# Nested flag branches, a reordered first chunk and a per-tile last output in an eight-chunk attention and feed-forward kernel

**Trace summary.** How to read it: one execution, slowest core, us unless ns; L and a number is a source line. 1 busy time by engine, 2 the same in 40 slices (tenths; PEclk the granted TensorE clock), 3 DMA queues, 4 the chain that set the end, 5 groups by cost and what they waited for, 6 DMA issues and landing times.

```text
span 801.0 us, 10953 instructions
## 1 busy us (share of the span) xinstructions
PE 784.6 (98%) x4110; PEld 671.4 (84%) x4110; DVE 462.0 (58%) x1153; ACT 322.9 (40%) x501; POOL 110.8 (14%) x132
## 2 busy tenths in 40 slices
PE   8889999999999999999999999999999999999996
PEld 7777888888888888888888888888888888888885
DVE  4876455754658446673467644675455753656234
ACT  4663623536134361444524353252632536134120
POOL 5635010200103001120012000120010200102000
PEclk9999999999999999999999999999999999999998
DMA  9700000100001000010000100000000100000000
GB/s 343 295 29 0 2 1 1 53 0 1 1 1 53 0 0 0 0 52 0 0 0 0 52 0 0 0 28 24 0 0 0 52 0 0 0 0 27 0 1 29
DMA packets 10666, 20.97 MB, mean 26 GB/s; under 512 B 656, under 2 KB 8976, under 8 KB 9232
## 3 DMA queue, kind: packets, MB, share of 16 engines
q1 hardware_dynamic: 9936, 19.92, 6.7%
q10 hardware_dynamic: 704, 0.67, 0.3%
HBM read 16.40 MB, written 4.19 MB: 26 GB/s over the span
## 4 chain that ended last, share of the span: by engine, by line
PE 94%; DVE 3%; issue 1%; ACT 0%; DMA 0%; POOL 0%; POOLq 0%; DVEq 0%
PE main L1029 58%; PE main L998 13%; PE side L908 4%; PE side L906 4%; PE side L907 4%; PE side L1046 4%; PE main L1046 3%; PE side L928 1%; PE side L971 1%; DVE hid_lo L588 1%; DVE gated L655 0%; PE side L1131 0%; DMA x_tok<-in_x 0%; PE main L1207 0%; PE side L1164 0%
## 5 line engine op out<-in xcount | busy, mean ns | idle before, releaser
L1029 PE MATMUL main<-hid_hi,w 128*128 128x512 f32 x1024 | 402.1, 393 | 2.5 <-ACT hid_hi L436 2.1
L1029 PE MATMUL main<-hid_lo,w 128*128 128x512 f32 x1024 | 400.0, 391 | 0.0
L1029 PEld LDWEIGHTS main<-hid_hi,w 128*128 128x128 f32 x1024 | 193.0, 188 | 41.9 <-issue 3.1
L1029 PEld LDWEIGHTS main<-hid_lo,w 128*128 128x128 f32 x1024 | 193.0, 188 | 38.8
L445 ACT ACTIVATE hid_new<-main,scales 128x512 f32<-128x512 f32 x128 | 88.1, 689 | 323.9 <-PE main L1029 323.5
L672 DVE CAST hid_hi<-hid_new 128x512 fp32r<-128x512 f32 x128 | 55.9, 437 | 251.0 <-ACT hid_new L445 250.5
L588 DVE TENSOR_TENSOR hid_lo<-hid_new,hid_hi 128x512 fp32r<-128x512 f32 x128 | 91.8, 717 | 4.4
L998 PE MATMUL main<-fT_lo,w 128*128 128x512 f32 x224 | 87.2, 389 | 0.0
L998 PE MATMUL main<-fT_hi,w 128*128 128x512 f32 x224 | 87.2, 389 | 0.0
L420 ACT ACTIVATE gated<-main,scales 128x512 f32<-128x512 f32 x56 | 38.6, 690 | 78.3 <-PE main L998 78.3
L338 POOL TENSOR_TENSOR att_rstd<-att_var_eps,neg_half 128x2 f32<-128x2 f32 x16 | 11.0, 689 | 322.8 <-DVE att_var_eps L704 322.8
(11 more groups left out here) (149 smaller groups left out, 1051.5 us busy)
## 6 DMA issues: line engine op xcount, KB each, us to landing
w_raw<-in_h SPq DMA_DIRECT2D x8, 1024.0 KB, 19.2
x_tok<-in_x SPq DMA_DIRECT2D x7, 512.0 KB, 3.7
out<-y_tok SPq DMA_DIRECT2D x7, 512.0 KB, 2.9
w_raw<-in_w SPq DMA_DIRECT2D x3, 1024.0 KB, 10.5
out<-y_tok SPq DMA_DIRECT2D x2, 256.0 KB, 2.3
x_tok<-in_x ACTq DMA_DIRECT2D x1, 256.0 KB, 3.8
x_tok<-in_x SPq DMA_DIRECT2D x1, 256.0 KB, 3.5
dense_raw<-in_ov SPq DMA_DIRECT2D x1, 256.0 KB, 4.2
```

The costliest lines, as they stand in the source:

```text
L1029: last = pe.matmul(main[o % 4][:, :], w_tile(f"h{n}", k, o * P, P), x, start=start, stop=stop)
```

**Timings so far.**

| what | us |
|---|---|
| median of 3 runs (lowest, highest) | 804.02 (802.94, 804.33) |
| profiled execution's own time | 802.8 |
| its span | 801.0 |
| PE busy, share of the span | 784.6, 98% |
| DVE, ACT, POOL busy | 462.0, 322.9, 110.8 |
| one chunk in the loop, first to first | 96.3 |

**Task.**

```python
x = x + _layernorm(_L0_attn_ref(_layernorm(x), qk, ov))   # causal softmax(x qk x^T / 16) x ov
h = silu(f @ w1.T * s1) * (f @ w2.T * s2)                  # f = _layernorm(x), 1024 hidden
h = gelu(h @ h1.T * t1)
h = gelu(h @ h2.T * t2)
x = x + _layernorm(h @ w3.T * s3)
```

**Patch.** The three branches are nested, so that the code for rounded weights follows itself without a jump over an `Else`. In chunk 0's attention ScalarE computes `sum_eps` (was VectorE), the values of tile 3 are multiplied later and into another bank, copies and low-bit sums have another order, the first norm of half 0 goes ahead of half 1's moments, and GpSimd rounds piece 2 after the first root. `shifts(0)` goes behind the layer. Chunk 1's norm is applied one tile earlier; the third flag's sum and flag come after chunk 1's transposes, and GpSimd rounds h2 and w3 only after `xT_lo`. The last chunk's output is centred and finished tile by tile, its last hidden tile is multiplied last for tiles 0 and 1, and it is stored in three parts, the last issued by ScalarE.

```diff
 # TensorE
+            read_flag(pe, low_any, 0)
             with pe.If_eq(low_any, 0):
                 first_layer_0(False)
+                read_flag(pe, low_any, 1)
+                with pe.If_eq(low_any, 0):
+                    first_to_scores(False)
+                    read_flag(pe, low_any, 2)
+                    with pe.If_eq(low_any, 0):
+                        other_chunks(False)
+                    with pe.Else():
+                        other_chunks(True)
+                with pe.Else():
+                    first_to_scores(True)
+                    other_chunks(True)
             with pe.Else():
                 first_layer_0(True)
-            read_flag(pe, low_any, 1)
-            with pe.If_eq(low_any, 0):
-                first_to_scores(False)
...
 # chunk 0 attention, TensorE
                 first_attend(1)
-                first_values(3)
                 first_scores(2)
                 first_scores(3)
                 first_probs_transposed(2)
+                first_values(3)
                 first_attend(2)
...
 # ScalarE
+            def first_sum_eps(h):
+                act.wait_ge(probs_set, 2 * h + 2)
+                half = slice(2 * h, 2 * h + 2)
+                act.activation(sum_eps[:, half], row_sum[:, half], ACT.Square, scale=EPS ** 0.5
+                               ).then_inc(sum_eps_set, 1)
...
                 softmax_first(1)
+                first_sum_eps(0)
                 copy(half_of(qT0, 1), two(side[1]), q_psum, 2, qT0_set, scale=SCORE_SCALE)
+                copy(v0[:, 2 * D:3 * D], side[3][:, 0:D], v0_psum, 2, v0_set[1])
                 sum_low(2)
-                copy(v0[:, 2 * D:4 * D], side[3][:, :], v_psum, 2, v0_set[1])
                 sum_low(3)
...
+                if isinstance(f, int) and f == 0:
+                    set_flag(2)          # after xT_hi; before it was ahead of body(0, 1)
                 h(1, 4)
...
 # VectorE, chunk 0
-                dve.scalar_tensor_tensor(sum_eps[:, half], row_sum[:, half], EPS, row_sum[:, half],
-                                         ALU.mult, ALU.mult).then_inc(sum_eps_set, 1)
+                if not isinstance(a, int) or a > 0:
+                    dve.scalar_tensor_tensor(sum_eps[:, half], row_sum[:, half], EPS, row_sum[:, half],
+                                             ALU.mult, ALU.mult).then_inc(sum_eps_set, 1)
...
 # VectorE, last chunk
+            def centre_out(f, j):
+                dve.wait_ge(ff_read, TT * f + j + 1)
+                dve.bn_stats(stats["out"][:, 6 * j:6 * j + 6], y_tile(j)).then_inc(stats_set["out"], 1)
+                dve.wait_ge(stats_set["out"], TT * f + j + 1)
+                dve.tensor_copy(wait_here[0:1, 1:2], wait_here[0:1, 0:1])
+                dve.bn_aggr(moments["out"][:, 2 * j:2 * j + 2],
+                            stats["out"][:, 6 * j:6 * j + 6]).then_inc(moments_set["out"], 1)
+                dve.wait_ge(moments_set["out"], TT * f + j + 1)
+                dve.tensor_scalar(var_eps["out"][:, j:j + 1], moments["out"][:, 2 * j + 1:2 * j + 2],
+                                  EPS, None, ALU.add).then_inc(var_eps_set["out"], 1)
+                dve.tensor_scalar(y_tile(j), y_tile(j), moments["out"][:, 2 * j:2 * j + 1], None,
+                                  ALU.subtract).then_inc(normed["out"], 1)
+            def finish_out(f, j):
+                dve.wait_ge(normed["out"], TT * f + j + 1)
+                dve.wait_ge(rstd_set["out"], 2 * f + j + 1)
+                dve.scalar_tensor_tensor(y_tile(j), y_tile(j), rstd["out"][:, j:j + 1],
+                                         col(resid, j, D), ALU.mult, ALU.add).then_inc(out_set, 1)
...
+                    for j in range(TT):
+                        read_out(f, j)
+                        centre_out(f, j)
+                        if j > 0:
+                            finish_out(f, j - 1)
+                    finish_out(f, TT - 1)
...
 # GpSimd
-                        pool.wait_ge(normed["x"], TT * a + TT)
+                        pool.wait_ge(xT_lo_set, DT)
                         for n in FLAG_PIECES[2]:
                             round_piece(n)
...
 # TensorE
+                    pe.wait_ge(low_flag_set, 3)            # in queries(0)
...
+                for some in (range(HT - 1), range(HT - 1, HT)):
+                    for j in (0, 1):
+                        last_layer(f, j, full, some)
+                for j in (2, 3):
                     last_layer(f, j, full)
...
 # stores of the last chunk
-            store(CHUNKS - 1, parts=2)
+            store(sp, CHUNKS - 1, 0, 2)
+            store(sp, CHUNKS - 1, 2, 1)
+            store(act, CHUNKS - 1, 3, 1)
```

More of the change, by code:

```diff
@@ L213, in sandwich_kernel @@
         xT0_set, qT0_set = sem("xT0_set"), sem("qT0_set")
-        v0_set = [sem(f"v0_set{h}") for h in range(2)]
+        v0_psum, v0_set = sem("v0_psum"), [sem(f"v0_set{i}") for i in range(3)]
         pT0_set = [sem(f"pT0_set{j}") for j in range(TT)]
@@ L223, in sandwich_kernel @@
         block = ctx.enter_context(nc.Block())
[L225 to L229, removed]
         flag_psum = [main[0], side[3], side[3]]
@@ L254, in wait_rounded, with store @@
             eng.wait_ge(pool_rounded, FLAG_PIECES[stage][-1] + 1)
+        def store(eng, f, j=0, n=TT):
+            eng.wait_ge(out_set, TT * f + j + n)
+            eng.dma_start(out[f, j * P:(j + n) * P, :].rearrange("(j p) d -> p j d", p=P),
+                          y_tok[:, j * D:(j + n) * D].rearrange("p (j d) -> p j d", j=n)
+                          ).then_inc(out_stored, 16)
         scores0_bank = [main[2], main[3], main[0], main[1]]
@@ L276, in load_piece @@
                 sp.dma_start(piece_place(n, w_raw), sources[name][:, c:c + PIECE]).then_inc(done, 16)
[L278 to L284, removed]
             sources = dict(W_PARTS)
@@ L310, in _ @@
                 raw_weights(2, range(len(pieces)))
-            store(0)
+            store(sp, 0)
             with sp.Fori(1, CHUNKS - 1) as i:
                 load_x(i + 1)
-                store(i)
-            store(CHUNKS - 1, parts=2)
-            sp.wait_ge(out_stored, 16 * CHUNKS + 32)
+                store(sp, i)
+            store(sp, CHUNKS - 1, 0, 2)
+            store(sp, CHUNKS - 1, 2, 1)
+            sp.wait_ge(out_stored, 16 * CHUNKS + 48)
         @block.gpsimd
@@ L333, in _, with root_of @@
                                base=0, pattern=[[-1, P]], channel_multiplier=1).then_inc(const_set, 1)
+            def root_of(n, some, count):
+                pool.wait_ge(var_eps_set[n], count)
+                pool.tensor_tensor(rstd[n][:, some], var_eps[n][:, some], neg_half[:, some],
+                                   ALU.pow).then_inc(rstd_set[n], 1)
             def root(n, c, h):
[L336 to L339, removed]
+                root_of(n, slice(2 * h, 2 * h + 2), 2 * c + h + 1)
             def roots(n, c):
@@ L369, in first @@
                 round_piece(1)
+                root("att", 0, 0)
                 round_piece(2)
-                root("att", 0, 0)
                 root("mid", 0, 0)
@@ L395, in body @@
                     roots("mid", a)
-                roots("out", f)
-                if a is not None:
+                if a is None:
+                    for j in range(TT):
+                        root_of("out", slice(j, j + 1), 2 * f + j + 1)
+                else:
+                    roots("out", f)
                     for j in range(TT):
@@ L502, in first @@
                 softmax_first(1)
+                first_sum_eps(0)
                 copy(half_of(qT0, 1), two(side[1]), q_psum, 2, qT0_set, scale=SCORE_SCALE)
+                copy(v0[:, 2 * D:3 * D], side[3][:, 0:D], v0_psum, 2, v0_set[1])
                 sum_low(2)
-                copy(v0[:, 2 * D:4 * D], side[3][:, :], v_psum, 2, v0_set[1])
                 sum_low(3)
[L507 to L510, removed]
+                softmax_first(2)
+                copy(pT0[:, TRI0[2]:TRI0[2] + 3 * P], pT0_bank[2][:, 0:3 * P], pT_psum, 3, pT0_set[2])
+                copy(v0[:, 3 * D:4 * D], side[1][:, 0:D], v0_psum, 3, v0_set[2])
+                softmax_first(3)
+                first_sum_eps(1)
+                copy(pT0[:, TRI0[3]:TRI0[3] + 4 * P], pT0_bank[3][:, 0:4 * P], pT_psum, 4, pT0_set[3])
                 set_flag(0)
@@ L530, in first @@
                         sum_low(s)
-                set_flag(2)
+                act.wait_ge(act_summed, len(ACT_SUMS))
             def body(f, a):
@@ L550, in body @@
                 for i in range(2):
-                    high(col(v_hi, i), side[i][:, :], v_psum, 2 * a + i + 1, v_hi_set)
+                    high(col(v_hi, i), side[i][:, :], v_psum, 2 * f + i + 1, v_hi_set)
                 h(1, 6)
@@ L578, in _ @@
             first()
-            run(act, body)
+            body(0, 1)
+            with act.Fori(1, CHUNKS - 1) as i:
+                body(i, i + 1)
+            body(CHUNKS - 1, None)
+            store(act, CHUNKS - 1, 3, 1)
```

(59 more changed lines are left out.)

**Predicted.** TensorE, busy for 98% of the span, was taken as the bound. Terms 1.8 + 1.7 + 0.4 + 1.5 + 0.9 + 0.6 = 6.9 us off 804.0 gave 797.1; predicted 797.2 us, range 794.8 to 800.4.

**After the run.** The edit saved 1.2% of the run time.

| | before | after |
|---|---|---|
| median of 4 runs (lowest, highest), us | 803.88 (802.94, 804.33) | 793.8 (793.63, 793.96) |
| profiled execution's own time, us | 802.8 | 793.89 |
| span, us | 801.0 | 792.1 |
| PE busy, us | 784.6 (98%) | 782.1 (99%) |
| mean granted clock | 0.995 | 0.999 |

The ratio is 0.9884, with a 95% interval from 0.9867 to 0.99. The kernel became 10.1 us faster by the medians and 8.9 us shorter by the spans of the two traces. All four executions of the kernel before lie above its profiled one (802.8 us), so the two figures measure different things.

What follows compares the result with a forecast made beforehand.

Steps and rivals of the forecast that it cites:

- The jump as the cause: Ahead of layer 1, TensorE's 2.09 us idle is the jump over the Else; nesting leaves a few tenths, saving 1.8 us.
- the third flag: The jump there costs 0.4 us, as chunk 0 takes that much longer there than the loop does.
- The clock as a consequence: After the gap ahead of layer 1, granted clock 0.50 between 50 and 52 us loses 1.7 us; without the gap, none.
- The size of the sum, and the median it was subtracted from: Whole kernel: savings of 6.9 us in all, subtracted from 804.0 us, give 797.1 us.
- sum_eps on VectorE costs 1.6 us and delays layer 0: Chunk 0's attention: without its 1.61 us on VectorE, layer 0 starts about 1.2 us earlier, plus 0.3 inside it.
- Rounding later frees VectorE: Ahead of chunk 1's queries: rounding later frees VectorE, and the 0.94 us wait for xT_lo goes, counted as 0.9 us.
- The output: At the end: tile by tile VectorE becomes the limit, about 2.0 us a tile; with a smaller last store, 0.6 us saved.
- The way to slower: In the loop: nesting moves its code so each of six rounds pays a 2.09 us gap, 12.5 us, ending at 809.6.

**Why the direction was right and the amount too small.**

**Main cause.** About half of the gain is the nesting of the three branches. Before, TensorE's code for rounded weights jumped over the raw-weight code after layer 0, and TensorE idled 2.09 us; after that gap its granted clock was 0.50 (1.2 GHz) for about 3.4 us, 1.7 us of lost work. With the branches nested and nothing else changed the gap was 0.12 us from product to product, the clock stayed at 1.00 and the span was 796.2 us instead of 801.0. With the jumps put back into the changed kernel, gap and half clock returned and the time was 797.8 us, against 793.8 on another chip.

**The jump as the cause: right.** The prediction read the gap as the jump over the Else and not as the wait for ScalarE's hid_hi that the profile names. Nested, layer 1 starts 1.26 us before that hid_hi ends. Four of 19 instruction transfers of 16 KB go with the two jumps, two at each. The Trainium skill, Runtime: NRT & Kernel Launch, "Instruction fetch mechanics", says that "A taken branch whose target isn't in the current 2-page window forces a DMA fetch of the target page before execution can continue". The trace agrees that there are transfers at the jump: one from 46.06 to 47.18 us, as layer 0's last products run, and one that begins at 49.40, with layer 1's first weight load. That load comes 2.2 us after the first transfer's end, and what fills this time is not shown. The term was too small: 2.24 us saved, not 1.8. At the third flag and around it 0.74 us were saved, not 0.4, and 0.64 of it by nesting alone.

**The clock as a consequence: right in the profiled execution, but taken as constant.** The term was 1.7 us, and the trace lost just that; nesting alone gave 1.60 us back in the same stretch. But the stretch at half clock does not seem to be in every execution. In 36 later executions of the kernel before, 19 had a mean clock of 0.998 and spans of 798.4 to 799.5 us, 17 had 0.995 or 0.996 and spans of 800.1 to 801.9 us.

**The size of the sum, and the median it was subtracted from: the steps that failed.** The prediction added its terms up to 6.9 us and the traces show 8.9, so 2.0 of the 3.4 us by which it missed are terms that were too small. Beside the jump (0.44) and the third flag (0.34) these are the start of layer 0 (0.42), the stretch inside it (0.25), the stretch with the wait for xT_lo (0.18) and the output (0.37). The prediction then took 804.0, a median, and subtracted terms read from one execution of 802.8. With the measured 8.9 us this would give 795.1, still inside the range of 794.8 to 800.4; median against median the change saved 10.1 us and left the range by 1.0. The kernel before ran 802.94 to 804.33 us in that comparison, its profiled execution being faster than all four. What made those four up to 1.5 us slower than the profiled one has no trace and stays open. A late start of layer 0 can do as much: one traced execution of the kernel that was nested and given a wait in place of the jump began it 1.5 us later than the nest alone, at the same clock. On another chip the kernel before took 801.17 us, and the changed kernel with one part undone, the output or sum_eps, took 794.5 or 794.4. Adding back the 0.96 or about 0.5 us that these parts are worth, the whole change is an estimated 7.3 to 7.6 us there, near the 6.9 that was forecast.

**sum_eps on VectorE costs 1.6 us and delays layer 0: right that it delayed, wrong about why it was long.** Layer 0 did start 1.62 us earlier (1.2 predicted). But with sum_eps put back on VectorE it started as early, and the operation took 0.16 us. It had taken 1.61 us because GpSimd was rounding a weight piece, which ended at the same moment, and the change put that rounding elsewhere. The Trainium skill, SBUF — State Buffer, "Who interferes with whom", states that a VectorE instruction with two SBUF inputs contends with a GpSimd instruction that reads SBUF. The trace agrees, 1.61 us beside the cast and 0.16 us without it. With sum_eps back on VectorE, layer 0 came 1.39 us sooner after the start of sum_eps than in the kernel before, so the rounding of that piece, put behind the root, is most of this gain. How the few tenths ahead of sum_eps divide between the other edits was not tried. The move to ScalarE itself gave 0.4 to 0.5 us inside layer 0.

**Rounding later frees VectorE: right that the wait goes.** The wait of 0.94 us for xT_lo is gone. Before, the rounding of five pieces began at 66.36 us, and the next low half took 2.26 us. After, it begins at 62.92, behind xT_lo, and it still slows the following low half to 2.26 us, but no product waits for that one:

```profile
60.96 0.69 DVE L602 TENSOR_TENSOR hid_lo<-hid_new,hid_hi 128x512 fp32r<-128x512 f32 x1
61.57 1.28 DVE L602 TENSOR_TENSOR xT_lo<-side,xT_hi 128x512 fp32r<-128x512 f32 x2
...
66.97 2.26 DVE L602 TENSOR_TENSOR hid_lo<-hid_new,hid_hi 128x512 fp32r<-128x512 f32 x1
```

The stretch from layer 1's start to the queries saved 2.78 us, 1.60 of them by nesting alone and 1.18 by the other edits. Chunk 1's norm also went one tile earlier, and no run has one of the two edits without the other. By the rows the rounding alone is enough to explain the wait: beside it the high and the low half ahead of xT_lo took 1.06 and 2.26 us where 0.43 and 0.69 are usual, an estimated 2.2 us of delay against a wait of 0.94.

**The output: right, a little too small.** VectorE became the limit as predicted, at 1.90 us a tile instead of 2.0. It ended 0.59 us earlier, and the smaller last store ended 0.38 us sooner behind it: 0.97 us, not 0.6. With the old output put back 0.96 us came back in the trace. The part of the store is less sure: with the jumps put back, the same small store ended 2.8 us behind VectorE, where it had ended 2.16 behind.

**The way to slower did not happen.** The prediction's way to slower was a gap in each round of the loop, since nesting moves the loop's code. A round still takes 96.31 us.

**What to carry to other kernels.**

Where an engine idles just behind an If with an Else, ask whether the code that runs next is the code that is written next, whatever releaser the profile names: nest the branches so that the usual path has no jump. A saving read from one trace belongs to that trace's own time; where the kernel's runs scatter by more than the terms of the sum, widen the range by the scatter. When a tiny operation takes ten times as long as it does elsewhere, look for what runs beside it on another engine and ends with it, and move that.

**What was not expected of the hardware.**

A gap of about 2 us was followed by about 3.4 us at half clock, it seems in only about half of the executions of the same kernel: 17 of 36 have the lower mean clock, and the two that were traced show 1.7 us lost. The half clock did not begin at a fixed distance either: by an estimate from the clock of each 1 us slice it began at the gap's end, 0.5 us behind it and 1.3 us behind it in the three traces with the jump. A gap of 1.64 us made by a wait had no such stretch in any of ten, by the mean clock.

The third flag's jump idled TensorE for 0.41 us in one trace of the kernel before and for nothing that shows in the other, where the second flag's idled it 2.09 and 2.08 us, although each fetches two transfers of code. The first transfer begins 1.0 us ahead of the last product's start at the second flag and 2.6 us ahead of it at the third, and in both places the next weight load comes 2.0 to 2.3 us after that transfer's end. So the idle time is less where more products are still queued when the jump is reached.
